# Causal attention: scores in a ring of three PSUM banks with one exponential per head, maxima in a ring of four

## The chip, the cores and the metric

One Trainium2 chip, eight cores, one program on all of them. Each core has TensorE (PE, matmuls into PSUM), ScalarE (ACT), VectorE (DVE), GpSimd (POOL) and SyncE (SP), each with its own instruction queue; they meet only through semaphores. PSUM has eight banks of 512 float columns. The metric is the time of the slowest core in microseconds (us), the median of the runs.

## The reference, cut to what matters

The model is four stages over one sequence of 2048 tokens of width 128: an oscillator layer, a mixture of experts, causal attention and six layers of windowed attention with feed-forward. Core `i` computes tokens `256*i` to `256*i+255`, with what they depend on before them. The change is in the causal attention alone:

```python
qkv = x @ W_qkv + b_qkv                       # 16 heads of 8 numbers
scores = jnp.einsum('bhqd,bhkd->bhqk', q, k) * D ** -0.5
scores = jnp.where(mask, scores, -jnp.inf)    # causal
probs = jax.nn.softmax(scores, axis=-1)
out = jnp.einsum('bhqk,bhkd->bhqd', probs, v) @ W_o + b_o
```

## The kernel before, in words

Each core holds 512 queries (four tiles of 128, of which columns 44 to 511 are needed) against 2048 keys (16 tiles of 128), for eight pairs of heads. Three products in bf16 parts stand for one in float32, so a head takes 48 to 52 rows of TensorE, and the two heads of a pair lie in its lower and upper 64 rows.

The softmax needs the maximum over the keys of each query before the exponentials. So there are two streams of work:

- Maxima (`maxima`, line 785; `part_maxima`, line 924): a matmul writes 128 queries against 512 keys into a bank ("slot"), and VectorE reduces it to one column. A pair of heads needs 32 such slots. They are reduced once more, split in three bf16 parts, turned, and copied by DMA into rows of `q_all` (`place_maxima`, line 751), so that the score matmul subtracts the maximum by itself.
- Weights (`weights`, line 812): step g takes key tile `g % 16` of pair `g // 16`; there are 128 steps. TensorE issues one filler matmul of 256 columns (`keep_busy`), then one score matmul for each head (keys by queries, 468 columns; the last four key tiles have 468, 384, 256 and 128 columns and two more matmuls that add the causal mask). ScalarE takes the exponential (line 915). Four matmuls with the values (`values`, line 832) follow once for two steps, two steps later.

The order on TensorE is written out (lines 880 to 892): weights(g), then two maxima of the next pair of heads, then on odd g the values of steps g-3 and g-2. The maxima run 12 slots and two a step ahead; with step 105 the last one is issued, and steps 106 to 127 have none. TensorE's queue is in order, so whatever it waits for holds all that stands behind.

The banks: scores of step g are in banks 0 and 1 for even g, 2 and 3 for odd g, and one ACTIVATE reads both banks of a step (`r.pairs`). The filler and the scores of g wait for `exp_done` of g-2 (line 816), since that step's banks are written again. Maxima take banks 5, 6 and 7 in turn; a pair of them waits until all slots but the one just before it are reduced (line 790, with `taken_for`, line 719). Bank 4 collects the values. The first 32 slots, before the first scores, go round seven banks.

Of the kernel before, what the change touches and what calls it, by code (L numbers as in the profile page):

```python
# [12 lines left out]
ACT = mybir.ActivationFunctionType  # L13
# [4 lines left out]
P = 128  # L18
# [68 lines left out]
def wait(engine, semaphore, value):  # L87

    if value > 0:
        engine.wait_ge(semaphore, value)  # L90
# [601 lines left out]
def causal_attention(nc, r, sem):  # L692


    banks = r.banks
    ring, acc = banks[5:8], banks[4]
    PAIRS = HEADS // 2

    MAXES = [(half, qt, kb) for qt in range(WTILES) for kb in range(BLOCKS) for half in range(2)]
# [13 lines left out]

    def slot_bank(slot):

        turns = [*banks[0:4], *ring] if slot < NM else ring
        return turns[slot % len(turns)]

    def taken_for(slot):

        return slot - 6 if slot < NM else max(NM, slot - 2)

    turned_slot, outputs_slot, used = [], [], 0
    for g in range(-1, LAST + 4):
        for k in range(maxima_by(g - 1) if g >= 0 else 0, maxima_by(g) if g >= 0 else NM + LEAD):
            used += 1
            if (k + 1) % NM == TURN and k + 1 > NM:
                turned_slot.append(used)
                used += 1
        if g == LAST_TURN:  # L730
            turned_slot.append(used)
            used += 1
        if g >= NSTEP + 4 and g % NSTEP == 4:
            outputs_slot.append(used)
            used += 1

    def turned_max(bank):
        return bank[0:24, 0:P]
# [10 lines left out]
    with nc.Block() as block:  # L749
# [31 lines left out]
        def _(pe):  # L781
# [30 lines left out]
            def weights(g):  # L812
                n, kt = g // NSTEP, g % NSTEP
                q0 = first_query(kt)

                wait(pe, sem.exp_done, g - 1)
                if kt == 0:
                    pe.wait_ge(*((sem.max_placed, 32 * n) if n > 0 else (sem.first_max_placed, 32)))
                keep_busy(banks[2 * (g % 2)])
                diag = kt >= WFIRST  # L820
                for half in range(2):
                    rows = slice(64 * half, 64 * half + ROWS)
                    mm = pe.matmul(banks[2 * (g % 2) + half][:, q0:BT], r.k_all[rows, n, kt * P:(kt + 1) * P], r.q_all[rows, n, q0:BT],  # L823
                                   start=True, stop=not diag, skip_group_check=True)
                if diag:
                    q1 = (kt - WFIRST + 1) * P
                    for half in range(2):
                        mm = pe.matmul(banks[2 * (g % 2) + half][:, q0:q1], r.ident_bf[:, :], r.causal_bf[:, 1, P - (q1 - q0):P], start=False,
                                       stop=True, skip_group_check=True)
                mm.then_inc(sem.weights_scored, 1)  # L830

            def values(j):

                n, kt0 = j // NTILE, 2 * (j % NTILE)
                pe.wait_ge(sem.exp_done, 2 * j + 2)
                if kt0 == 0:

                    wait(pe, sem.acc_copied, n)
                    if n == 0:
                        pe.wait_ge(sem.v_taken, 4)  # L840
                for strip in range(4):
                    half, kt = strip // 2, kt0 + strip % 2
                    q0 = first_query(kt)
                    v0 = (kt * HEADS + 2 * n + half) * (D_C + 1)
                    mm = pe.matmul(acc[32 * strip:32 * strip + V_COLS, q0:BT], r.v_flat[:, v0:v0 + V_COLS],  # L845
                                   r.weights[:, kt % 4, half, q0:BT],
                                   start=kt0 == 0, stop=kt0 == NSTEP - 2, skip_group_check=True)
                mm.then_inc(sem.valued, 1)
# [45 lines left out]
        @block.scalar  # L894
        def _(act):
            def copy_sums(n):
                act.wait_ge(sem.valued, (n + 1) * NTILE)

                if n > 0:
                    act.wait_ge(sem.slot_taken, outputs_slot[n - 1] + 1)  # L900
                act.wait_ge(sem.acc_cleared, 1)
                act.copy(r.acc_sb[:, FIRST_Q:], acc[:, FIRST_Q:]).then_inc(sem.acc_copied, 1)  # L902

            act.wait_ge(sem.v_cleared, 1)
            for q in range(4):
                act.wait_ge(sem.vC_made, q + 1)
                act.copy(r.v_aug[:, 4 * q:4 * q + 4, :, 0:D_C],
                         banks[(5, 6, 7, 4)[q]][:, :].rearrange("p (t h d) -> p t h d", t=4, d=D_C)).then_inc(sem.v_taken, 1)
            place_maxima(act, 0, sem.first_max_placed)
            for g in range(LAST):  # L910
                q0 = first_query(g % NSTEP)
                act.wait_ge(sem.weights_scored, g + 1)

                wait(act, sem.valued, max(0, g // 2 - 1))
                act.activation(r.weights[:, g % 4, :, q0:BT], r.pairs[g % 2][:, :, q0:BT], ACT.Exp).then_inc(sem.exp_done, 1)  # L915
                if g > NSTEP and g % NSTEP == 2:
                    copy_sums(g // NSTEP - 1)
            copy_sums(PAIRS - 1)
# [1189 lines left out]
```

## Time and profile before

| | us |
|---|---|
| median of 3 runs | 971.61 (968.89 to 974.79) |
| the profiled execution, its own time | 979.23 |
| span of its slowest core, core 1 | 976.8 |
| busy in that span: PE / DVE / ACT | 804.1 / 619.9 / 536.8 |
| exponentials of line 915, 128 of them: busy, idle before them | 109.6, 100.1 |
| reductions of line 927, 256 of them: busy, idle before them | 148.5, 56.4 |
| the first and the last exponential start at | 245.4, 441.9 |

The span runs from the first to the last instruction of a core. Busy time is counted once where instructions of an engine overlap. The idle time before a group is put down to what ended it. PE is busy for most of the span, but each stage has its own limit, so what counts here is the stretch from 245 to 443.

### The profile page before, as it was taken

How to read it: one execution, taken by the hardware profiler on the slowest of the kernel's cores; microseconds unless marked ns; L12 is line 12 of the kernel's file. 1: busy time of each engine (PE TensorE's matmuls, PEld its weight loads, DVE VectorE, ACT ScalarE, POOL GpSimd, SP SyncE). 2: the span in 40 equal slices, each digit the busy share in tenths (PEclk: the TensorE clock that was granted, in tenths of full speed). 3: DMA queues.
4: the chain of work that ended last, by engine and by line, in shares of the span. 5: the costliest groups of instructions: out<-in, count | busy, mean ns of one | idle time of the engine just before them, and what ended most of it. 6: DMA issues, size and time to landing. Idle time of an engine off the chain costs nothing. (4 is left out here: it accounts for less than half of the span.)

```text
span 976.8 us, 18332 instructions; the slowest of 8 cores (950.6 to 976.8 us)
## 1 busy us (share of the span) xinstructions
PE 804.1 (82%) x6391; PEld 439.9 (45%) x6391; DVE 619.9 (63%) x1630; ACT 536.8 (55%) x1514; POOL 207.3 (21%) x255
## 2 busy tenths in 40 slices
PE   2567799672999999996898889898889989879987
PEld 1366333320232333333455545554564556456566
DVE  4996578654777777713675576466746655664663
ACT  2311368500555555573786576566846656765782
POOL 0100100000120000000563055205503530640340
PEclk9788589755899999997999988997999798998896
DMA  4100040045100000000620161024206203410210
GB/s 116 35 1 1 10 155 0 12 66 62 25 1 1 2 2 1 2 1 10 170 68 21 41 158 42 17 77 114 53 2 162 54 17 85 108 30 17 56 29 6
DMA packets 31365, 44.63 MB, mean 46 GB/s; under 512 B 6995, under 2 KB 27062, under 8 KB 30374
## 3 DMA queue, kind: packets, MB, share of 16 engines
q1 hardware_dynamic: 29100, 42.72, 18.3%
q8 instruction: 51, 0.84, 0.4%
q10 hardware_dynamic: 1470, 0.57, 0.3%
q14 instruction: 40, 0.33, 0.1%
q0 software_dynamic: 704, 0.18, 0.1%
HBM read 20.48 MB, written 0.13 MB: 21 GB/s over the span
## 5 line engine op out<-in xcount | busy, mean ns | idle before, releaser
L927 DVE TENSOR_REDUCE part_max<-psum 128x1 f32<-128x512 f32 (+3 forms) x256 | 148.5, 635 | 56.4 <-PE psum L794 54.0
L915 ACT ACTIVATE weights<-psum 128x936 f32<-128x936 f32 (+3 forms) x128 | 109.6, 886 | 100.1 <-PE psum L823 76.5
L1298 ACT ACTIVATE probs<-psum,neg_max,q_scale 128x86 f32<-128x86 f32 (+5 forms) x320 | 130.8, 425 | 44.9 <-DVE neg_max L1380 44.8
L1351 DVE TENSOR_TENSOR products<-psum,tabs 128x464 f32<-128x464 f32 (+5 forms) x192 | 89.5, 526 | 50.1 <-ACT sq_k L1268 34.1
L1436 POOL TENSOR_TENSOR probs<-probs,inv_sums 128x344 f32<-128x344 f32 (+5 forms) x96 | 63.8, 665 | 113.1 <-DVE inv_sums L1389 77.2
L1139 PE MATMUL psum<-ys,w_qk 128*128 128x464 f32 (+5 forms) x192 | 77.7, 530 | 8.9 <-PEq L1467 6.5
L1216 PE MATMUL psum<-turned_sb,v_win 86*64 86x54 f32 (+5 forms) x1280 | 56.5, 231 | 31.2 <-DVE turned_sb L1397 30.5
L794 PE MATMUL psum<-k_all,q_all 49*128 49x512 bf16 (+3 forms) x256 | 62.4, 406 | 23.8 <-DVE part_max L927 20.4
L1151 PE MATMUL psum<-w_v,ys 128*86 128x512 f32 (+5 forms) x160 | 81.4, 634 | 0.0
L1397 DVE COPY turned_sb<-psum 86x512 f32<-86x512 f32 (+5 forms) x96 | 56.8, 591 | 30.4 <-PE psum L1201 30.2
L1216 PEld LDWEIGHTS psum<-turned_sb,v_win 86*64 86x64 f32 (+5 forms) x1280 | 50.2, 143 | 42.5 <-DVE turned_sb L1397 41.1
L1201 PE MATMUL psum<-ident,probs 128*86 128x128 f32 (+5 forms) x320 | 56.2, 292 | 15.2 <-ACT v_win L1259 10.3
L1428 POOL TENSOR_TENSOR k_sum<-products,swapped 128x464 f32<-128x464 f32 (+5 forms) x48 | 47.2, 983 | 95.3 <-DMA swapped<-products 71.4
L1298 ACT ACTIVATION_READ_ACCUMULATOR probs<-psum,neg_max,q_scale 128x1 f32 x320 | 66.1, 207 | 0.0
L845 PE MATMUL psum<-weights,v_flat 128*32 128x468 f32 (+3 forms) x512 | 61.2, 541 | 1.9 <-ACT acc_sb L902 1.9
L1201 PEld LDWEIGHTS psum<-ident,probs 128*86 128x86 f32 (+5 forms) x320 | 35.0, 139 | 40.6 <-issue 29.5
L755 POOL DMA_DIRECT2D q_all<-max_rows x14 | 7.7, 552 | 213.3 <-DVE max_rows L952 212.9
L810 PEld LDWEIGHTS psum<-mask_bf,ident_bf 128*128 128x128 bf16 x128 | 12.9, 101 | 78.9 <-issue 36.3
L578 ACT ACTIVATE scaled_exp<-psum,select 128x128 f32<-128x128 f32 x128 | 37.0, 494 | 20.6 <-DVE select L549 7.6
L810 PE MATMUL psum<-mask_bf,ident_bf 128*128 128x256 bf16 x128 | 36.8, 287 | 13.3 <-DMA q_all<-max_rows 12.9
L1389 DVE RECIPROCAL inv_sums<-sums 128x3 f32<-128x3 f32 (+1 forms) x96 | 15.9, 170 | 48.7 <-ACT probs L1298 48.4
L1307 ACT COPY attn<-psum 128x432 f32<-128x432 f32 (+11 forms) x54 | 24.6, 456 | 39.9 <-PE psum L1216 39.9
(240 smaller groups left out, 1528.3 us busy)
## 6 DMA issues: line engine op xcount, KB each, us to landing
w_qk<-in_w_qk SPq DMA_DIRECT2D x6, 1024.0 KB
swapped<-products SPq DMA_DIRECT2D x32, 116.0 KB, 2.3
swapped<-products SPq DMA_DIRECT2D x32, 108.0 KB, 2.3
swapped<-products SPq DMA_DIRECT2D x32, 98.0 KB, 2.2
w_v<-in_w_v SPq DMA_DIRECT2D x6, 512.0 KB
wo<-in_w_out SPq DMA_DIRECT2D x6, 512.0 KB
swapped<-products SPq DMA_DIRECT2D x32, 90.5 KB, 2.2
swapped<-products SPq DMA_DIRECT2D x32, 81.5 KB, 2.2
```

The lines of the kernel that those rows point to most:

```text
L794: mm = pe.matmul(bank[:, 0:keys], r.q_all[rows, m, qt * P:(qt + 1) * P], r.k_all[rows, m, kb * BT:kb * BT + keys], start=True, stop=not di ...
L845: mm = pe.matmul(acc[32 * strip:32 * strip + V_COLS, q0:BT], r.v_flat[:, v0:v0 + V_COLS], r.weights[:, kt % 4, half, q0:BT], start=kt0 == ...
L915: act.activation(r.weights[:, g % 4, :, q0:BT], r.pairs[g % 2][:, :, q0:BT], ACT.Exp).then_inc(sem.exp_done, 1)
L927: dve.tensor_reduce(r.part_max[:, half, qt, kb:kb + 1], slot_bank(slot)[:, 0:max_keys(qt, kb)], AX.X, ALU.max).then_inc(sem.slot_taken, 1)
L1139: pe.matmul(bank[:, 0:WIN - x0], r.w_qk[s][:, i, u * P:(u + 1) * P], r.ys[:, x0:WIN], start=True, stop=True).then_inc(sem.projected, 1)
L1151: pe.matmul(v_bank(j)[0:kc, :], r.ys[:, first:first + kc], r.w_v[s][:, half * BT:(half + 1) * BT], start=True, stop=True).then_inc(sem.v_m ...
L1201: mm = pe.transpose(t_ps[0:kc, g * P:(g + 1) * P], r.probs[:, n % 3, part, g * kc:(g + 1) * kc], r.ident[:, :])
L1216: mm = pe.matmul(o_ps[64 * part:64 * part + 64, c * qc:(c + 1) * qc], r.v_win[0:kc, c, head * DH:(head + 1) * DH], r.turned_sb[0:kc, part, ...
L1298: e = act.activation(r.probs[:, n % 3, part, g * kc:(g + 1) * kc], s_ps[part][:, g * kc:(g + 1) * kc], ACT.Exp, bias=r.neg_max[:, n % 2, i ...
L1351: dve.tensor_tensor(r.products[:, n % 2, j, x0:WIN], bank[:, 0:WIN - x0], r.tabs[:, s, j, x0:WIN], ALU.mult).then_inc(sem.multiplied, 1)
L1397: dve.tensor_copy(r.turned_sb[0:kc, part, 0:cols], t_ps[0:kc, 0:cols]).then_inc(sem.turned_copied, 1)
L1436: pool.tensor_tensor(probs, probs, r.inv_sums[:, n % 2, of_head(part)].unsqueeze(2).to_broadcast([P, lay.pairs, kc]), ALU.mult).then_inc(s ...
```

## The change

The four banks of the scores become three, and the fourth (bank 3) goes to the maxima. The scores are now a ring of single banks: the banks of step g are `(2g) % 3` and `(2g+1) % 3`. ScalarE issues two exponentials for a step, one for each head, each from one bank, and each counts in `exp_done`. The filler and the scores of step g wait for `2g-1` exponentials: all of step g-2 and the first of step g-1. A pair of maxima may be written while two earlier slots are still unreduced. The first 32 slots go round the same seven banks in the same order as before.

```diff
-    ring, acc = banks[5:8], banks[4]
+    score_ring, ring, acc = banks[0:3], (banks[3], *banks[5:8]), banks[4]
...
-        turns = [*banks[0:4], *ring] if slot < NM else ring
+        turns = [*score_ring, *ring] if slot < NM else ring
...
-        return slot - 6 if slot < NM else max(NM, slot - 2)
+        return slot - 6 if slot < NM else max(NM, slot - 3)
...
+    def score_bank(g, half):
+        return score_ring[(2 * g + half) % 3]
...
-                wait(pe, sem.exp_done, g - 1)
+                wait(pe, sem.exp_done, 2 * g - 1)
...
-                keep_busy(banks[2 * (g % 2)])
+                keep_busy(score_bank(g, 0))
...
-                    mm = pe.matmul(banks[2 * (g % 2) + half][:, q0:BT], r.k_all[rows, n, kt * P:(kt + 1) * P], r.q_all[rows, n, q0:BT],
+                    mm = pe.matmul(score_bank(g, half)[:, q0:BT], r.k_all[rows, n, kt * P:(kt + 1) * P], r.q_all[rows, n, q0:BT],
...
-                pe.wait_ge(sem.exp_done, 2 * j + 2)
+                pe.wait_ge(sem.exp_done, 4 * j + 4)
...
-                act.activation(r.weights[:, g % 4, :, q0:BT], r.pairs[g % 2][:, :, q0:BT], ACT.Exp).then_inc(sem.exp_done, 1)
+                for half in range(2):
+                    act.activation(r.weights[:, g % 4, half, q0:BT], score_bank(g, half)[:, q0:BT], ACT.Exp).then_inc(sem.exp_done, 1)
```

Here is ScalarE from the first exponential to the first copy of the summed values, before (the shapes are partitions x heads x queries; xN stands for N rows alike):

```order
L915 ACTIVATE weights<-psum 128x2x468 [waits weights_scored] x4
L915 ACTIVATE weights<-psum 128x2x468 [waits valued,weights_scored] x9
L915 ACTIVATE weights<-psum 128x2x384 [waits valued,weights_scored]
L915 ACTIVATE weights<-psum 128x2x256 [waits valued,weights_scored]
L915 ACTIVATE weights<-psum 128x2x128 [waits valued,weights_scored]
L915 ACTIVATE weights<-psum 128x2x468 [waits valued,weights_scored] x3
L902 COPY acc_sb<-psum 128x468 [waits acc_cleared,valued]
```

And here is ScalarE in the changed kernel, where the first pair of heads ends and the second begins:

```order
L919 ACTIVATE weights<-psum 128x384 [waits valued,weights_scored]
L919 ACTIVATE weights<-psum 128x384
L919 ACTIVATE weights<-psum 128x256 [waits valued,weights_scored]
L919 ACTIVATE weights<-psum 128x256
L919 ACTIVATE weights<-psum 128x128 [waits valued,weights_scored]
L919 ACTIVATE weights<-psum 128x128
L919 ACTIVATE weights<-psum 128x468 [waits valued,weights_scored]
L919 ACTIVATE weights<-psum 128x468
```

Each ACTIVATE has become two, of half the columns; the first of them carries the waits, so it starts when the scores of both heads are there, and the second waits for nothing.

TensorE's instructions stand in the same order in both kernels. This is an even and an odd step at full width in the kernel before, with the values that follow (the first waits of L810 and L794 are the ones whose numbers change):

```order
L810 MATMUL psum<-mask_bf,ident_bf 128x256 [waits exp_done]
L823 MATMUL psum<-q_all,k_all 128x468 x2
L794 MATMUL psum<-k_all,q_all 128x512 [waits slot_taken] x2
L810 MATMUL psum<-mask_bf,ident_bf 128x256 [waits exp_done]
L823 MATMUL psum<-q_all,k_all 128x468 x2
L794 MATMUL psum<-k_all,q_all 128x512 [waits slot_taken] x2
L845 MATMUL psum<-weights,v_flat 32x468 [waits acc_copied,exp_done]
```

Nothing moved here: the wait of L810 asks for half a step more of the exponentials, that of L794 for one reduction less.

## Rows read from the trace of the kernel before

**Rows 1.** The cores: span and mean granted clock of TensorE.

```profile
core 1: 976.8 us, clock 0.890
...
die 0 (median of its cores): 957.7 us, clock 0.907
```

**Rows 2.** Stretches of core 1: busy us by engine, PEclk, DMA share, GB/s.

```profile
243.00:253.00 10.00, 8.54 (x35) 1.77 (x35) 4.71 (x8) 3.95 (x5) 0.00 (x0) 0.50 0.38 65
300.00:400.00 100.00, 91.76 (x651) 30.45 (x651) 76.03 (x155) 54.03 (x66) 4.33 (x8) 1.00 0.01 1
418.00:443.00 25.00, 23.84 (x195) 7.97 (x187) 2.02 (x9) 18.08 (x23) 1.08 (x2) 1.00 0.01 1
```

**Rows 3.** Timeline, steps 102 and 103: start, length, engine, group [idle before <-releaser].

```profile
412.15 0.28 PE L810 MATMUL psum<-mask_bf,ident_bf 128*128 128x256 bf16 x1
412.36 0.37 PE L823 MATMUL psum<-q_all,k_all 52*128 52x468 bf16 x2
412.57 0.38 PE L794 MATMUL psum<-k_all,q_all 49*128 49x512 bf16 x2
412.77 1.79 ACT L915 ACTIVATE weights<-psum 128x936 f32<-128x936 f32 x2 [1.37 <-PE psum L823]
412.88 0.28 PE L810 MATMUL psum<-mask_bf,ident_bf 128*128 128x256 bf16 x1
412.98 2.48 DVE L927 TENSOR_REDUCE part_max<-psum 128x1 f32<-128x512 f32 x4 [1.06 <-PE psum L794]
...
413.73 0.39 PE L794 MATMUL psum<-k_all,q_all 49*128 49x512 bf16 x2 [0.26 <-DVE part_max L927]
414.05 0.99 PE L845 MATMUL psum<-weights,v_flat 128*32 128x468 f32 x8
414.98 0.28 PE L810 MATMUL psum<-mask_bf,ident_bf 128*128 128x256 bf16 x1
```

**Rows 4.** Waits from 253 to 418: total us, times, longest.

```profile
PEld psum L794 <- DVE part_max L927: 23.4, 51, 0.6
...
PE psum L794 <- DVE part_max L927: 10.3, 39, 0.4
```

**Rows 5.** Groups by shape, 245 to 444: xcount | busy, mean ns | idle before.

```profile
L927 DVE TENSOR_REDUCE part_max<-psum 128x1 f32<-128x512 f32 x172 | 108.5, 685 | 51.1 <-PE psum L794 50.7
L915 ACT ACTIVATE weights<-psum 128x936 f32<-128x936 f32 x104 | 95.7, 952 | 87.4 <-PE psum L823 76.5 <-PE psum L828 10.8
...
L915 ACT ACTIVATE weights<-psum 128x512 f32<-128x512 f32 x8 | 4.8, 598 | 10.3 <-PE psum L828 10.3
...
L902 ACT COPY acc_sb<-psum 128x468 f32<-128x468 f32 x8 | 4.4, 549 | 1.0 <-PE psum L845 1.0
...
L915 ACT ACTIVATE weights<-psum 128x256 f32<-128x256 f32 x8 | 3.1, 384 | 1.9 <-PE psum L828 1.9
```

**Rows 6.** Timeline, the two steps 124 and 125, without maxima.

```profile
438.39 0.28 PE L810 MATMUL psum<-mask_bf,ident_bf 128*128 128x256 bf16 x1
...
439.00 0.27 PE L810 MATMUL psum<-mask_bf,ident_bf 128*128 128x256 bf16 x1
439.19 1.66 ACT L915 ACTIVATE weights<-psum 128x936 f32<-128x936 f32 x2 [0.34 <-PE psum L828]
```

**Rows 7.** Timeline, the two steps 120 and 121, without maxima.

```profile
434.47 0.28 PE L810 MATMUL psum<-mask_bf,ident_bf 128*128 128x256 bf16 x1
...
434.99 0.28 PE L810 MATMUL psum<-mask_bf,ident_bf 128*128 128x256 bf16 x1
```

**Rows 8.** Timeline, the last copy of the sums and the matmul that waits for it.

```profile
443.24 0.55 ACT L902 COPY acc_sb<-psum 128x468 f32<-128x468 f32 x1 [1.00 <-PE psum L845]
...
443.84 1.07 PE L856 MATMUL psum<-strip_sum,acc_sb 128*128 128x18 f32 x8 [0.68 <-ACT acc_sb L902]
```

**Rows 9.** Timeline, the fillers that open steps 2 and 4, at the lower clock.

```profile
247.52 0.42 PE L810 MATMUL psum<-mask_bf,ident_bf 128*128 128x256 bf16 x1
...
251.91 0.40 PE L810 MATMUL psum<-mask_bf,ident_bf 128*128 128x256 bf16 x1
```

More of the change, by code:

```diff
@@ L827, in weights @@
                     for half in range(2):
-                        mm = pe.matmul(banks[2 * (g % 2) + half][:, q0:q1], r.ident_bf[:, :], r.causal_bf[:, 1, P - (q1 - q0):P], start=False,
+                        mm = pe.matmul(score_bank(g, half)[:, q0:q1], r.ident_bf[:, :], r.causal_bf[:, 1, P - (q1 - q0):P], start=False,
                                        stop=True, skip_group_check=True)
```

## The prediction

> **What bounds the kernel now.** I read the cores first. Core 1 is the slowest of the profiled execution, so its trace is the one read here; its mean clock is 0.890 against 0.907 for its die's median [rows 1]. That gap does not come from the stage of the change, as the next view shows. The stretches by time say that in the attention's main part, 300 to 400, TensorE's granted clock is 1.00 (2.4 GHz) and PE is busy 91.8 of 100 us, DVE 76.0 and ACT 54.0; in the last part, where no maxima are left, PE is busy 23.8 of 25 us and ACT 18.1 [rows 2]. So TensorE sets the pace in both, nearly alone in the last part, and with a wait in the first.
>
> Which wait that is shows in the timeline of one even and one odd step at full width [rows 3]. The filler (L810) opens step 102 at 412.15, the one of step 103 stands at 412.88, 0.73 later, and the one of step 104 at 414.98, 2.10 later. The two steps take 2.83 us. Inside them PE waits once: its filler and scores of step 103 are through at about 413.31 (0.21 for the filler and 0.21 for the scores, as in step 102), and the next pair of maxima starts only at 413.73, because the first of the two slots before must be reduced. DVE began at 412.98, one reduction lasts 0.685 [rows 5], so it ended at 413.66 and PE went on 0.07 later. That is 0.42 us lost from start to start; the idle time in the row, 0.26, is smaller because it counts from the modelled end of the scores. The view of waits counts 39 of these with 10.3 us of idle PE, a mean of 0.26, so the pair shown is typical, and 12 more in which only the weight load waited [rows 4]. ScalarE is not waited for in these rows: its two exponentials end together at 414.56.
>
> **What the fourth maxima bank takes away.** A pair of maxima may now be written while two slots are unreduced, so the wait at 413.31 goes. 39 waits of 0.42 are 16.4 us. The 12 small ones are worth between nothing and 0.16 (0.42 less 0.26) each, I take 1. The first steps, before 253, and the matmul that turns the maxima wait on the same count and give about 1 more. Sum: -18.5, with bounds of -16.5 and -20. VectorE doesn't become the bound: four reductions back to back take 2.48 with the last one's length, so they come every (2.48 - 0.685) / 3 = 0.60, and four need 2.4 us of a pair of steps that will last 2.9.
>
> **What the three score banks add.** The filler of step g waits for the first exponential of g-1, where it waited for the whole of g-2, long done. The filler is ahead of the scores, the maxima and the values on TensorE's queue, so all of them wait. From the filler of an even step g to that of g+1, the chain is now:
> - filler to scores 0.21 and scores to the start of the exponential 0.41 (412.15, 412.36, 412.77 [rows 3]);
> - the exponential of 128x468, not in the trace. Rows on either side: 384 ns for 256 columns and 598 for 512; on the line through 256 and 936 (952 ns) each column costs (952 - 384) / 680 = 0.835 ns, and 468 columns make 561. The copy of 128x468 out of PSUM on the same engine took 549 [rows 5]. I take 0.56; the bounds are 0.50 and 0.60;
> - from its end to TensorE 0.06: the last copy ended at 443.79 and the matmul that waited for it began at 443.84 [rows 8]. DVE to PE above was 0.07.
>
> That makes 1.24 in place of 0.73: +0.51. Two maxima (0.31, from 412.57 to 412.88) are all the work that stands between, and they already lie inside the 0.73. In the odd step that follows, four value matmuls (0.92, from 414.05 to 414.98) and two maxima lie behind the scores; the exponential ends inside them and nothing is added. That the scores' signal is given once for both heads means that the first exponential can't start earlier than the old one did.
>
> Over two steps this is 0.21 + 0.41 + 0.56 + 0.06, then 0.21 + 0.21 + 0.31 + 0.92 without a wait, together 2.89 against 2.83. The two edits nearly cancel.
>
> There are 53 even steps with maxima (0 to 104), eight to a head pair. Five are like this one. One holds the eight matmuls of L856 between the two fillers, 1.07 us from first to last [rows 8], which covers the exponential: nothing added. Two have the causal mask, where the filler is 0.80 ahead of the exponential's start (438.39 to 439.19) and 0.61 ahead of the next filler [rows 6]; two maxima make that 0.61 about 1.0, and the new chain is 0.80 + 0.56 + 0.06 = 1.42: +0.4 with 468 columns, +0.2 with 256. A head pair adds 5 x 0.51 + 0.6 = 3.15, and 53 / 8 of them add 20.9. Against -18.5 the main part costs +2.4.
>
> **The last 22 steps.** Here there are no maxima and so nothing to gain. The fillers of steps 120 and 121 are 0.52 apart (434.47, 434.99 [rows 7]) and will be 1.24 apart: +0.72. Of the 11 even steps six are like this, 4.3 us; four have the mask, two at +0.81 (1.42 against 0.61) and two with 256 columns, whose exponential is 0.18 shorter, at +0.63, 2.9 us; one holds L856 and adds nothing. About 0.7 comes off where TensorE waited for ScalarE or for a copy anyway. Sum: +6.5.
>
> ScalarE does more, 128 further instructions, but not enough to bind. Two exponentials back to back now take 1.79, so they come every 0.84, 0.11 less than one lasts; two halves will come in 2 x (0.56 - 0.11) = 0.90 a step, where a step lasts 1.24 or more. Copies of the sums (L902) start up to 0.1 later, which costs nothing where TensorE is late itself, and their wait shrinks a little: -0.4.
>
> **The sum** is -18.5 + 20.9 + 6.5 - 0.4 = +8.5 us. Against the profiled execution, 979.2 with a span of 976.8, this makes 987.7. That execution is 7.6 above the median of the runs, mainly by clock outside this stage, so I add the 8.5 to the median: 971.6 + 8.5 = 980.1. Whatever comes after the stage waits for its end and moves with it.
>
> **Rivals.**
>
> *TensorE's clock falls.* The new pauses make PE less busy: about 0.5 us more of 1.5 to 2 in the last part. The row at 418 holds 1.00 with PE busy 95%, and 300 to 400 holds it with 92%, pauses of 0.42 included; from 243 to 253 the clock is 0.50 [rows 2], and two steps took 251.91 - 247.52 = 4.39 instead of 2.83 [rows 9]. Ten us at that level hold 2.3 pairs of steps instead of 3.5, a loss of some 3.5 us. A later rise at the start, or one fall of some 15 us, makes the sum +13 to +14, 985; swinging all the way might cost +40. Against it: the filler is there to keep TensorE busy, the pauses are 0.5 us each, and the ones of 0.42 did not disturb the clock. The Trainium skill, in "TensorE: Matmul & The Clock Gate", section "A second HAM failure mode: psum-queue depth-cycling", tells of a kernel whose TensorE paused briefly between groups of matmuls while it went round PSUM banks, and whose clock went up and down for it. By that page this change should do the same; the rows of 300 to 400, with just such pauses and a clock of 1.00, speak against it so far. Chance 0.10.
>
> *The pause is smaller than the chain says.* If the first half's signal comes when the next one may start (0.11 before its end), or a half lasts 0.50, each of about 56 even steps that wait saves 0.06 to 0.11: 3.4 to 6.2 us, and the sum is +2.5 to +5, 975. The rows for a copy and for two smaller exponentials speak against it; chance 0.16.
>
> *Only the ring of maxima counts, and the kernel gets faster.* If the filler were never held, for instance because the exponential's first half is done before two maxima are through, the -18.5 would stand alone: 953. It decides from an exponential of under 0.05 us (0.73 less 0.21, 0.41 and 0.06). A mixed form needs the removed waits at their upper bound, -20, and an exponential of 0.40: 20.9 and 6.5 fall by 9 together, and the sum is -2. Chance 0.04 for anything under zero by that mechanism.
>
> *The change has no hold on the time* because another engine or a transfer ends this stage: PE's share of 92 and 95% leaves no room for that; chance 0.02, 971.6.
>
> **How the numbers follow.** The forecast has the remaining 0.68, with its own range of +4.5 to +12 (0.06 on 56 exponentials either way is 3.4; the removed waits 1.5 to 2). A measurement here tells a difference from none at about 0.5%, 4.9 us. Forecast: 0.60 of its 0.68 above that. With the clock's 0.10 and 0.06 of the small pause, slower gets 0.76; within 0.5% are the other 0.08 of the forecast, 0.10 of the small pause and 0.02 of no hold, 0.20 in all; faster keeps 0.04. The range of 8 in 10 goes from 974, where the small pause begins, to 987, which holds one fall of the clock.
>
> **What would show it.** In the changed kernel's trace: the idle time of L797 (maxima) before DVE part_max near zero, where it was 10.3 and 23.4; a filler that waits for ACT in nearly every even step, with 1.24 between the fillers of an even and an odd step and 1.65 to the next; exponentials of 128x468 at 0.56; the last maxima within 3 us of where they were, seen from the first exponential, and the last exponential 8 to 9 us later. If the last maximum comes 10 us or more earlier, the filler isn't held and the forecast is wrong. If the granted clock is below 1.00 between 255 and 440, the second case is at work.

## The result and the profile after

The changed kernel takes 1009.8 us (median of 7 runs, 1000.5 to 1021.0) against 971.1 before (7 runs, 964.3 to 977.1). The ratio is 1.039, with a 95% interval of 1.033 to 1.044: slower by 38.8 us, where 8.5 were forecast, and far outside the range of 974 to 987.

The page of the changed kernel (its slowest core; line, engine, operation, xcount | busy us, mean ns | idle before it, releaser):

```profile
L931 DVE TENSOR_REDUCE part_max<-psum 128x1 f32<-128x512 f32 (+3 forms) x256 | 150.6, 634 | 82.5 <-PE psum L797 75.7
L919 ACT ACTIVATE weights<-psum 128x468 f32<-128x468 f32 (+3 forms) x256 | 121.2, 526 | 123.3 <-PE psum L826 93.3
...
L797 PE MATMUL psum<-k_all,q_all 49*128 49x512 bf16 (+3 forms) x256 | 69.7, 458 | 13.3 <-DVE part_max L931 7.5
...
L813 PE MATMUL psum<-mask_bf,ident_bf 128*128 128x256 bf16 x128 | 40.4, 316 | 35.5 <-ACT weights L919 20.8
```

L931 and L919 answer to L927 and L915 of the table of before. ScalarE is busy 11.6 us more, VectorE 2.1. What grew is waiting: both now wait longer for TensorE's matmuls, and TensorE's filler (L813) waits 20.8 us for the exponentials (L919). The mean matmul of the maxima (L797) lasts 458 ns and was 406 before. The work is the same, so this points at the clock: two such matmuls of 512 columns lie in 0.38 us at a clock of 1.00 [rows 3] and in 0.63 at 0.50 (core 0 of before, in its first steps).

That page is of an execution in which one die ran slower than the other (its cores 0 and 1 had a granted clock of 0.81 for 149 and 145 us after the exponentials), and such executions are left out of the ratios here, so I read a second profile of the same kernel, 1002.6 us, whose two dies are alike. Its cores:

```profile
core 3: 963.1 us, clock 0.906
core 4: 973.0 us, clock 0.897
...
core 7: 999.8 us, clock 0.863
die 0 (median of its cores): 969.6 us, clock 0.901
die 1 (median of its cores): 969.9 us, clock 0.901
```

The median core is about 12 us above that of before (957.7 for die 0 [rows 1]), but the slowest one is 30 above the median, and the metric is the slowest. So there are two questions: what all cores lose, and what core 7 loses.

**What all cores lose.** Core 4 of this execution, its exponentials and reductions (duration min/median/max, first and last start):

```profile
L919 ACT ACTIVATE weights<-psum x256: 272/556/596, 238.4 to 442.7; 128x468 f32<-128x468 f32 x104, 128x384 f32<-128x384 f32 x8, 128x256 f32<-128x256 f32 x8, 128x128 f32<-128x128 f32 x8
...
L931 DVE TENSOR_REDUCE part_max<-psum x256: 282/682/698, 199.4 to 410.8; 128x1 f32<-128x512 f32 x104, 128x1 f32<-128x128 f32 x8, 128x1 f32<-128x256 f32 x8, 128x1 f32<-128x384 f32 x8
```

The reductions of before, on its core 1, whose exponentials start from 245.4 to 441.9:

```profile
L927 DVE TENSOR_REDUCE part_max<-psum x256: 280/682/693, 206.0 to 417.8; 128x1 f32<-128x512 f32 x104, 128x1 f32<-128x128 f32 x8, 128x1 f32<-128x256 f32 x8, 128x1 f32<-128x384 f32 x8
```

From the first to the last exponential (from here on "the stage") it is 442.7 - 238.4 = 204.3 us, against 441.9 - 245.4 = 196.5 before: +7.8. The last reduction starts 410.8 - 238.4 = 172.4 after the first exponential; before it was 417.8 - 245.4 = 172.4 too. So the part with maxima costs nothing and the last 22 steps cost 7.8 us.

Steps 102 and 103 in the timeline of core 4, in answer to [rows 3]:

```profile
405.08 0.28 PE L813 MATMUL psum<-mask_bf,ident_bf 128*128 128x256 bf16 x1
405.30 0.37 PE L826 MATMUL psum<-q_all,k_all 52*128 52x468 bf16 x2
405.50 0.38 PE L797 MATMUL psum<-k_all,q_all 49*128 49x512 bf16 x2
405.71 1.01 ACT L919 ACTIVATE weights<-psum 128x468 f32<-128x468 f32 x2 [1.18 <-PE psum L826]
405.92 2.53 DVE L931 TENSOR_REDUCE part_max<-psum 128x1 f32<-128x512 f32 x4 [1.06 <-PE psum L797]
406.32 0.28 PE L813 MATMUL psum<-mask_bf,ident_bf 128*128 128x256 bf16 x1 [0.44 <-ACT weights L919]
...
407.06 0.99 PE L848 MATMUL psum<-weights,v_flat 128*32 128x468 f32 x8
407.98 0.28 PE L813 MATMUL psum<-mask_bf,ident_bf 128*128 128x256 bf16 x1
```

The fillers are 1.24 apart and then 1.66, where they were 0.73 and 2.10. The wait for a reduction is gone, and the second filler waits for ScalarE. [Rows 4] had the maxima matmul waiting for a reduction, 23.4 us as its weight load saw it and 10.3 as the matmul did. On this core no such line is left from 247 to 411. The filler waits for an exponential instead (total us, times, longest):

```profile
PEld psum L813 <- ACT weights L919: 71.7, 94, 0.9
...
PE psum L813 <- ACT weights L919: 17.2, 45, 0.4
```

**What core 7 loses.** Its exponentials start from 240.8 to 473.0, a stage of 232.2 us, 27.9 longer than core 4's with the same instructions:

```profile
L919 ACT ACTIVATE weights<-psum x256: 273/557/597, 240.8 to 473.0; 128x468 f32<-128x468 f32 x104, 128x384 f32<-128x384 f32 x8, 128x256 f32<-128x256 f32 x8, 128x128 f32<-128x128 f32 x8
```

The stretches by time tell why; first core 7, then core 4 (busy us of PE, PEld, DVE, ACT, POOL; then PEclk):

```profile
243.00:253.00 10.00, 9.53 (x41) 1.72 (x40) 5.63 (x10) 4.45 (x9) 0.00 (x0) 0.50 0.16 31
253.00:300.00 47.00, 45.26 (x199) 10.34 (x196) 24.21 (x46) 18.66 (x39) 7.32 (x6) 0.50 0.00 0
300.00:325.00 25.00, 24.19 (x109) 5.19 (x106) 13.28 (x27) 9.53 (x22) 1.14 (x2) 0.50 0.01 1
328.00:440.00 112.00, 99.64 (x728) 32.26 (x726) 86.88 (x172) 67.10 (x142) 4.34 (x8) 1.00 0.01 1
```

```profile
247.00:253.00 6.00, 5.21 (x38) 1.31 (x37) 4.57 (x9) 3.71 (x9) 0.00 (x0) 1.00 0.00 0
253.00:300.00 47.00, 42.07 (x307) 13.92 (x307) 36.75 (x75) 27.97 (x62) 8.46 (x8) 1.00 0.01 1
```

Core 7 did not leave the lower level (1.2 GHz) until after 325, some 85 us into the stage; in the same 47 us it did 199 matmuls where core 4 did 307. Before, all eight cores had the higher clock within 8.1 us of the first exponential. Three profiles of the changed kernel, 24 cores, show five such cores: two, two and one, with stages of 216 to 232 us. The rest lie between 203 and 211. One such core among eight is enough for the metric.

The cores at 209 to 211 have a third loss, a fall in the last steps. Core 3 of the second profile, stage 210.8:

```profile
405.00:417.00 12.00, 8.86 (x68) 2.73 (x67) 1.04 (x6) 7.61 (x18) 1.08 (x2) 1.00 0.01 2
418.00:437.00 19.00, 16.99 (x72) 4.40 (x72) 0.43 (x2) 8.94 (x18) 0.00 (x0) 0.50 0.00 0
```

PE was busy 74% from 405 to 417, the part with the pauses and no maxima, and then had 19 us at the lower level. Twelve of the 24 cores fell like this for 17 us or more.

### The profile page after: what moved, and what is told of

Same layout as the page of the kernel before. It is cut to its first block and busy times, and to the rows that moved or that the text cites. A ratio compares the mean times of both kernels' runs of the same rounds, so it can differ in the third digit from the quotient of the medians.

```text
span 1005.5 us, 18460 instructions; the slowest of 8 cores (960.4 to 1005.5 us)
## 1 busy us (share of the span) xinstructions
PE 834.5 (83%) x6391; PEld 446.3 (44%) x6391; DVE 622.4 (62%) x1630; ACT 548.1 (55%) x1642; POOL 206.7 (21%) x255
## 5 line engine op out<-in xcount | busy, mean ns | idle before, releaser
L931 DVE TENSOR_REDUCE part_max<-psum 128x1 f32<-128x512 f32 (+3 forms) x256 | 150.6, 634 | 82.5 <-PE psum L797 75.7
L919 ACT ACTIVATE weights<-psum 128x468 f32<-128x468 f32 (+3 forms) x256 | 121.2, 526 | 123.3 <-PE psum L826 93.3
L1220 PE MATMUL psum<-turned_sb,v_win 86*64 86x54 f32 (+5 forms) x1280 | 58.6, 238 | 27.7 <-DVE turned_sb L1401 27.2
L797 PE MATMUL psum<-k_all,q_all 49*128 49x512 bf16 (+3 forms) x256 | 69.7, 458 | 13.3 <-DVE part_max L931 7.5
L848 PE MATMUL psum<-weights,v_flat 128*32 128x468 f32 (+3 forms) x512 | 74.1, 644 | 0.9 <-ACT acc_sb L905 0.9
L813 PE MATMUL psum<-mask_bf,ident_bf 128*128 128x256 bf16 x128 | 40.4, 316 | 35.5 <-ACT weights L919 20.8
L813 PEld LDWEIGHTS psum<-mask_bf,ident_bf 128*128 128x128 bf16 x128 | 13.3, 104 | 122.0 <-ACT weights L919 84.4
L1205 PE MATMUL psum<-ident,probs 128*86 128x128 f32 (+5 forms) x320 | 58.9, 303 | 9.4 <-ACT v_win L1263 6.7
L826 PE MATMUL psum<-q_all,k_all 52*128 52x468 bf16 (+3 forms) x256 | 52.6, 408 | 0.0
```

Of the source, the lines that this page charges most:

```text
L797: mm = pe.matmul(bank[:, 0:keys], r.q_all[rows, m, qt * P:(qt + 1) * P], r.k_all[rows, m, kb * BT:kb * BT + keys], start=True, stop=not di ...
L919: act.activation(r.weights[:, g % 4, half, q0:BT], score_bank(g, half)[:, q0:BT], ACT.Exp).then_inc(sem.exp_done, 1)
L931: dve.tensor_reduce(r.part_max[:, half, qt, kb:kb + 1], slot_bank(slot)[:, 0:max_keys(qt, kb)], AX.X, ALU.max).then_inc(sem.slot_taken, 1)
L1205: mm = pe.transpose(t_ps[0:kc, g * P:(g + 1) * P], r.probs[:, n % 3, part, g * kc:(g + 1) * kc], r.ident[:, :])
L1220: mm = pe.matmul(o_ps[64 * part:64 * part + 64, c * qc:(c + 1) * qc], r.v_win[0:kc, c, head * DH:(head + 1) * DH], r.turned_sb[0:kc, part, ...
```

## The experiments

My theory after the result: the pause that the new wait puts into every even step costs its 8 us as forecast, and also keeps TensorE so little occupied that in the opening its clock stays low on some cores, and falls in the last steps. The rivals: that twice as many exponentials cost the time; that the going round of banks disturbs the clock; that the time is lost elsewhere, by chance.

**Two exponentials, nothing else.** The kernel before, with its banks and its waits:

```diff
-                act.activation(r.weights[:, g % 4, :, q0:BT], r.pairs[g % 2][:, :, q0:BT], ACT.Exp).then_inc(sem.exp_done, 1)
+                for half in range(2):
+                    act.activation(r.weights[:, g % 4, half, q0:BT], banks[2 * (g % 2) + half][:, q0:BT], ACT.Exp).then_inc(sem.exp_done, 1)
...
-                wait(pe, sem.exp_done, g - 1)
+                wait(pe, sem.exp_done, 2 * g - 2)
```

> The banks and waits of the kernel before; only each exponential is two, one per head. Theory (the later wait of the filler makes the pauses, and these keep TensorE's clock at its lower level): ScalarE is busier by some 10 us but nobody waits for it, 0 to +1.5 us against before, and the clock rises within 25 us of the first exponential on every core, as before. Rival (the doubled exponentials on ScalarE themselves cost the time): +5 us or more. Rival (the clock trouble comes with the bank cycling): no trouble here either.

Measured: 1.010 of before (1.002 to 1.020). Six cores have a stage of 197.3 to 197.5, +1.0 us, and their clock rises as early as before. Two have 203; their clock fell for 10 to 14 us where the maxima end. So ScalarE's extra work costs 1 us by itself, as a stage, and the first rival falls. The two falls show that the last steps can lose the clock without the new pause. Where the rest of the 1% lies is not shown: the profiled execution took 968.5 us, less than the median of before.

**The later wait, with three maxima banks.** As above, with one number changed:

```diff
-                wait(pe, sem.exp_done, 2 * g - 2)
+                wait(pe, sem.exp_done, 2 * g - 1)
```

> As the run with two exponentials, with the filler and scores of step g held until the first exponential of g-1 is done; maxima keep three banks, scores their four. Theory: the pause of 0.5 us in every even step is here, so the clock stays at 0.5 for long stretches at the start of the stage on several cores, and the whole is +25 to +50 us against before, about the changed kernel's time. At full clock the stage is 8 to 14 us longer than before: while TensorE waits for ScalarE, VectorE catches up, and the wait for a maxima bank nearly vanishes even with three banks. Rival (the rings of three and four banks disturb the clock): clock as in the kernel before, +8 to +14 us. Rival (my sum, where the fourth bank is worth 18 us by itself): stage at full clock +27 us.

Measured: 1.020 of before (1.011 to 1.029), some 19 us where the theory gave 25 to 50. At the high clock, but for about 3 us in the last steps, the stage is 207.7 us, +11.2, inside the 8 to 14. The last reduction starts 175.9 after the first exponential on core 7 (first and last start of the reductions below; its first exponential is at 240.6):

```profile
L928 DVE TENSOR_REDUCE part_max<-psum x256: 281/681/693, 201.2 to 416.5; 128x1 f32<-128x512 f32 x104, 128x1 f32<-128x128 f32 x8, 128x1 f32<-128x256 f32 x8, 128x1 f32<-128x384 f32 x8
```

With four banks it was 172.4. So, once TensorE pauses for ScalarE, the fourth maxima bank is worth 3.5 us and not 18.5: the wait that it removes would mostly have vanished by itself. No core stayed low in the opening, which the theory had asked for and which is what the rival of the rings gave; the last steps fell back for 17 us on three cores and for 48 on a fourth.

**The same once more**, for that count:

> Two exponentials and the later wait with three maxima banks once more, for a second profile. At full clock the stage is 207.7 us again. Open is whether this kernel too keeps the lower clock in its opening on some core, as the changed kernel did on two of eight in each profile: with the pauses as the cause alone, I expect one or two cores over 220; if none is in 16, the fourth maxima bank takes part, since it lets TensorE's work stand in another pattern.

Measured: stages of 207.7 to 216.2, and again no core stayed low in the opening, none in 16. By my expectation the fourth bank would then take part. The rows speak against that reading. The opening of core 0 of this run, then of core 1 of the first profile of the changed kernel, one of the five that stayed low:

```profile
240.79 0.40 PE L810 MATMUL psum<-mask_bf,ident_bf 128*128 128x256 bf16 x1 [0.23 <-ACT weights L916]
241.12 0.57 PE L823 MATMUL psum<-q_all,k_all 52*128 52x468 bf16 x2
...
242.46 0.42 PE L810 MATMUL psum<-mask_bf,ident_bf 128*128 128x256 bf16 x1
```

```profile
233.40 0.40 PE L813 MATMUL psum<-mask_bf,ident_bf 128*128 128x256 bf16 x1 [0.23 <-ACT weights L919]
233.73 0.57 PE L826 MATMUL psum<-q_all,k_all 52*128 52x468 bf16 x2
...
235.07 0.42 PE L813 MATMUL psum<-mask_bf,ident_bf 128*128 128x256 bf16 x1
```

Filler to filler 1.67 in both, the same pause of 0.23. TensorE does the same work at the same distances; what differs is when the stage begins, measured from the clock's last fall to the first exponential. By the records of the clock four of the five low cores began 49.5 or 49.6 us after it, and none of the 19 others did (the nearest 49.4 and 49.7). The fifth began at 42.8, and three at 42.9 were not held. No core of late_wait in two profiles began at either moment; the nearest are 49.9 and 43.5. So the moment takes part, and these 16 cores are no test of the pause or of the fourth bank. Whether the bank takes part stays open. Nor did a core of the kernel before begin there in its profile (43.6 to 43.8 and 50.0 to 50.2); one of two_exps began at 49.6 and was not held.

**The filler ahead of the wait.** In the changed kernel the filler waits as before and only the scores wait for the new number:

```diff
-                wait(pe, sem.exp_done, 2 * g - 1)
+                wait(pe, sem.exp_done, 2 * g - 2)
...
                 keep_busy(score_bank(g, 0))
+                wait(pe, sem.exp_done, 2 * g - 1)
```

> The changed kernel with the filler ahead of the wait: it waits for 2g-2 exponentials (long done) and only the scores for 2g-1. Theory: the filler is off the chain (1.24 becomes 1.03 from scores to scores), TensorE pauses 0.3 us instead of 0.5; at full clock the stage is 2 to 5 us shorter than before. Whether 0.3 us of pause still lets the clock rise is what the run tells: if it does on all cores, 0.99 to 1.00 of before; if not, 1.01 to 1.03. Rival (the clock trouble has nothing to do with the pauses): spread of spans over the cores as in the changed kernel, +20 us or more.

Measured: 0.998 of before (0.994 to 1.003). Seven cores have a stage of 192.3 to 192.6, -4.0; one has 204.0 with a late rise and a fall. The 256 filler columns moved from behind the wait into the pause take 12 us off the changed kernel's 204.4, and most of its clock trouble. The moment doesn't explain that: three of the seven cores began at 49.5 or 49.6, where four cores of the changed kernel stayed low, and had the higher clock within 8.5 us. This supports the theory from the side of the pauses.

**A larger filler, behind the wait.** `BUSY = 512` for `BUSY = 256` in the changed kernel:

> The changed kernel with a filler of 512 columns instead of 256, still behind the wait: 0.107 us more of work in each of 128 steps at the higher clock, 0.21 at the lower, pauses as in the changed kernel. Theory (clock by how busy TensorE is): the clock rises early on all cores; stage about 22 us longer than before, +20 to +26 us on the whole, with all cores alike. Rival (the filler's size is of no matter to the clock): the changed kernel's spread and 14 us or more on top, +50 us.

Measured: 1.025 of before (1.016 to 1.034). All eight stages are 216.2 to 216.5, none with a fall. On core 7:

```profile
233.00:238.00 5.00, 4.77 (x21) 0.93 (x24) 2.98 (x6) 2.58 (x6) 0.00 (x0) 0.50 0.45 89
242.00:300.00 58.00, 52.24 (x355) 15.51 (x354) 42.26 (x84) 32.43 (x69) 8.46 (x8) 1.00 0.01 1
...
415.00:448.00 33.00, 26.41 (x179) 7.75 (x178) 2.79 (x10) 20.62 (x45) 1.08 (x2) 1.00 0.01 1
```

The stage is 20 us longer than before and 12 longer than the changed kernel's at high clock, and yet the whole, 1.025 of before, is no slower than the changed kernel's 1.039. The two intervals just meet.

**A smaller filler.** `BUSY = 128`, in the changed kernel and in the one before:

> The changed kernel with a filler of 128 columns instead of 256. At full clock its stage would be 7 us shorter than the changed kernel's 204, about 197. Theory (the clock of a core stays low when TensorE's pauses outweigh its work; 512 columns had no such core in 8, 256 had four in 16): most of the eight cores stay at the lower clock for tens of us in the opening, stages of 220 us or more, the whole above the changed kernel's. Rival (which core stays low is chance that the filler doesn't bear on): one to three cores of eight, others at 197.

> The kernel before with a filler of 128 columns. Theory: without the wait in the even steps TensorE's pauses are short even so, and the stage is up to 4 us shorter or the same (VectorE takes the time) with an early rise on most cores. Rival (the filler alone decides, pauses or not): as many cores with a low clock as in the changed kernel with 128 columns.

Measured: the changed kernel with 128 columns took 1005.2 us. Only core 4 has the 196.7 that the high clock gives. Core 2 rises as early but falls later (207.1), five have 205 to 212 and core 7 has 231.6; these six stayed low for 32 us of the stage or more. Most cores are late, as the theory had it, but for less time: only one has the 220 us that I had expected of them. Cores 4 and 7:

```profile
245.00:258.00 13.00, 11.64 (x89) 3.65 (x85) 10.43 (x23) 7.14 (x17) 5.96 (x6) 1.00 0.01 2
```

```profile
245.00:258.00 13.00, 12.53 (x56) 2.20 (x54) 8.36 (x18) 5.13 (x11) 0.68 (x2) 0.50 0.00 0
258.00:300.00 42.00, 40.61 (x188) 10.33 (x190) 22.76 (x44) 17.46 (x37) 7.78 (x7) 0.50 0.01 1
300.00:314.00 14.00, 13.54 (x68) 2.74 (x60) 7.29 (x12) 5.59 (x13) 0.00 (x0) 0.50 0.00 0
```

The kernel before with 128 columns has stages of 195.6 to 197.2 on all eight, rises early on all, and falls for 3 to 7 us here and there: 973.6 us. So the small filler alone doesn't hold the clock down in the opening, and neither do the pauses with a large one; a small filler with the pauses does, on six of eight cores, a middle one on five of 24, and a large one on none of eight. The six owe something to the moment: four of them began 49.5 us after the fall. A fifth began at 50.1, where the middle filler was never late.

**A larger filler in the opening and the last steps only**, in the changed kernel, and then in the opening only:

```diff
-                keep_busy(score_bank(g, 0))
+                keep_busy(score_bank(g, 0), 2 * BUSY if g < 8 or g >= 104 else BUSY)
```

> The changed kernel with a filler of 512 columns in steps 0 to 7 and from step 104 on, 256 in all others. Theory: the clock rises within 12 us of the first exponential on all cores and doesn't fall in the last steps; the added columns cost 8 x 0.2 and 24 x 0.1 = 4 us, so the stage takes 207 to 209 us on every core, and the whole is +11 to +17 us against before, some 25 us less than the changed kernel. Rival (chance or the bank order decides on the clock): single cores with long stretches at the lower level as in the changed kernel, +35 us.

> The changed kernel with a filler of 512 columns in steps 0 to 7 alone. Theory (two separate weak places of the clock, the opening and the last steps): the opening costs 1.2 us and no core stays at the lower clock past 12 us; the last steps fall back for 3 to 20 us on several cores as in the changed kernel, so stages of 205 to 212 us. Rival (one cause for both, mended by either): stages of 205.5 on all cores. Rival (the opening was good luck when both were changed): a core with 225 us or more.

Measured: with both, 1.010 of before (1.006 to 1.014), and stages of 206.5 to 206.9 on all eight cores. This is the changed kernel without its clock trouble, at 2.4 us for the filler columns: +9.5 us of the 38.8 are left. The slowest core of each of the changed kernel's seven executions has a mean clock of 0.841 to 0.867; of the eleven executions with both fillers ten have 0.883 to 0.906 (the eleventh, 1046.4 us, has 0.787). With the opening alone, one execution of 988.2 us, the stages are 204.1 to 204.5 on all eight, and the last steps don't fall either. (Six of its cores had a clock of 0.81 for 144 to 151 us after the stage, so its whole time says little.) Core 0 in the last steps:

```profile
414.00:426.00 12.00, 9.46 (x76) 2.83 (x68) 1.62 (x7) 7.04 (x16) 1.08 (x2) 1.00 0.01 2
426.00:444.00 18.00, 13.85 (x103) 4.65 (x101) 0.43 (x2) 13.01 (x27) 0.00 (x0) 1.00 0.00 0
```

I had expected a fall, as all 24 cores of the changed kernel but two had one of at least 3 us. So my theory of two separate weak places is wrong; a shift of the work by about 1 us in the opening was enough to spare the last steps. How is open.

Nor is it the moment that spares the opening. At the lower clock 512 columns last 0.61 us and 256 last 0.40, so the first exponential comes some 0.2 us later behind the larger filler, and what was 49.5 or 49.6 is now about 49.7 or 49.8. Eleven of the 24 cores of busy512, kick and kick_start began at 49.6 to 49.8, and all had the higher clock within 8.4 us.

**The changed kernel a second and a third time:**

> The changed kernel once more, for a second profile of all eight cores. Theory (pauses keep the clock low): every core whose clock rises early takes 204 us from the first to the last exponential, with the last maxima 172.5 after the first exponential; some cores stay at the lower clock far past the usual 8 to 11 us and take 10 to 30 us more, and this is where the slowest core's time is. Rival (the lost time is spread over the later stages, which the change doesn't touch): the stage takes 204 to 211 us on all cores and the slowest core is slow after it.

> The changed kernel a third time, for the count of cores that stay low in the opening. By the two profiles so far, two of eight each: I expect 1 to 4 of 8 with a stage of 220 us or more, and the slowest core among them. If none, the two profiles overstated it and the slowest core's loss must be sought in the last steps and after the stage.

Measured: 1002.6 and 989.9 us. The first is shown above and came as expected. In the third profile one core rose late, with a stage of 216.4, and the slowest core is another, with 209.4 and a slow rest, 1 us above it. So I was wrong to expect a core of 220 us or more there, and the slowest one among the late ones; by that expectation this execution's loss, the least of the kernel's nine, lies in the last steps and after the stage. A core at 226 or 232 us makes the large losses, and one is not always there.

**The waits taken apart.** The filler and the first head's scores wait for 2g-2 exponentials, only the second head's scores for 2g-1:

```diff
-                wait(pe, sem.exp_done, 2 * g - 1)
+                wait(pe, sem.exp_done, 2 * g - 2)
...
                 for half in range(2):
                     rows = slice(64 * half, 64 * half + ROWS)
+                    if half == 1:
+                        wait(pe, sem.exp_done, 2 * g - 1)
```

> The changed kernel with the waits taken apart: the filler and the first head's scores of step g wait for 2g-2 exponentials, only the second head's scores for 2g-1. Theory (the price is what stands behind the wait): filler and first scores leave the chain, the pause in an even step falls from 0.5 to about 0.2 us. The last maxima are 10 us nearer the first exponential than before (162), the last steps still lose 3 to 4 us, stage 189 to 191 us against 196.4. The clock has less to complain of than with the filler alone ahead: -4 to -8 us against before on the whole. Rival (the fourth maxima bank is worth nothing once TensorE has pauses): stage not under 192.

Measured: 1.004 of before (1.000 to 1.007), slower than expected. The last reduction starts 163.0 us after the first exponential, -9.4 as forecast. But seven cores fell for 24 us where the maxima end and had stages of 200.1 to 200.4. The eighth rose 7 us later than they and did not fall: 194.3. Core 0:

```profile
400.00:420.00 20.00, 19.21 (x134) 6.32 (x130) 8.77 (x20) 13.27 (x29) 1.08 (x2) 1.00 0.01 1
421.00:444.00 23.00, 22.56 (x91) 5.75 (x91) 0.43 (x2) 11.19 (x23) 0.00 (x0) 0.50 0.00 0
```

PE reads 96% busy ahead of that fall, and 98% from 300 to 400. That is a warning on the reading: the ends of matmuls are modelled, so pauses of 0.2 us don't show in the busy share, and the share doesn't tell whether the clock will hold: here it fell behind 96%, and in kick_start it held with 79 and 77%.

**The same with the larger filler in the opening and the last steps:**

> The run with the waits taken apart, with the filler of 512 columns in steps 0 to 7 and from 104 on. Theory: the fall of 24 us at the lower clock that seven of eight cores had from about 175 us into the stage goes, and with it 10 us less 2.5 for the larger filler; stage 191 to 193 us on all cores, -3 to -6 us against before on the whole. Rival (the fall comes from the change of the work's pattern where the maxima end, whatever the filler): stage 200 again.

Measured: 0.998 (0.993 to 1.002). Stages of 193.3 to 193.8 on all eight; the fall is gone. The stage is 2.8 us shorter than before, and the whole, -2 us, just missed the 3 to 6 that I expected. After the stage six cores of the profiled execution had a granted clock of 0.81 for 138 to 152 us. Core 3 in such a stretch:

```profile
810.00:880.00 70.00, 64.29 (x634) 40.43 (x633) 43.12 (x122) 45.07 (x161) 28.95 (x37) 0.81 0.28 77
```

**Aimed at beating both.** The same waits up to step 106; from step 107 on, with no maxima left, bank 3 goes back to the scores, which have four banks again and wait for 2g-2; larger filler in steps 0 to 7 and 104 to 115:

```diff
     def score_bank(g, half):
+        if g >= PAIRED:
+            return ((banks[2], banks[0]), (banks[1], banks[3]))[g % 2][half]
         return score_ring[(2 * g + half) % 3]
...
-                    if half == 1:
+                    if half == 1 and g < PAIRED:
                         wait(pe, sem.exp_done, 2 * g - 1)
```

> Aimed at beating both: waits taken apart as above, and from step 107, when no maxima are left, scores take four banks again, so nothing in the last 21 steps waits for the exponentials of the step before; filler of 512 columns in steps 0 to 7 and 104 to 115. Theory: last maxima 163 to 164 us after the first exponential (172.4 before), last steps 24 to 26 us as before, stage 187.5 to 190 us on all cores, 0.990 to 0.995 of before. Rival (VectorE or a bank hand-over takes the gain): 192 us or more.

Measured: 0.990 of before (0.985 to 0.995), 967.2 us. All eight stages are 188.6 to 189.0, -7.6. Core 0, with a last reduction 163.6 after the first exponential and 25.1 us for what follows:

```profile
L928 ACT ACTIVATE weights<-psum x256: 271/556/594, 239.4 to 428.1; 128x468 f32<-128x468 f32 x104, 128x384 f32<-128x384 f32 x8, 128x256 f32<-128x256 f32 x8, 128x128 f32<-128x128 f32 x8
...
L940 DVE TENSOR_REDUCE part_max<-psum x256: 277/681/693, 200.3 to 403.0; 128x1 f32<-128x512 f32 x104, 128x1 f32<-128x128 f32 x8, 128x1 f32<-128x256 f32 x8, 128x1 f32<-128x384 f32 x8
```

The idea of the change, one maxima bank more for one score bank less, does pay; its waits and its last steps made it lose.

## Why the prediction was wrong, point by point

- **The chain of the even step: right.** 1.24 from filler to filler was forecast, and steps 102 and 103 have 1.24 and 1.66. An exponential of 128x468 lasts 0.560 us, forecast 0.56.
- **The fourth maxima bank, -18.5, and the later wait, +20.9: near as a sum, no prices by themselves.** The wait that goes and the wait that comes lie in the same two steps and hide each other. The prediction took the bank's 18.5 with the old waits in place, and the 20.9 with the wait for a reduction already gone. Late_wait takes them in the other order and finds +3.5 for the later wait and -3.5 for the bank behind it. The sum was forecast as +2.4 for the part with maxima and came out as 0.0. No run has the bank alone, so the 18.5 is not measured.
- **The last 22 steps: nearly right.** +6.5 forecast; +7.8 measured, with some 3 us at the lower clock in them. In kick_start, without a fall, they take 30.8 against 24.1, +6.7.
- **The sum: right for a core whose clock behaves.** 204.3 against 196.5, +7.8, for 8.5 forecast; 1.010 in the run with the larger filler.
- **TensorE's clock: the step that failed.** I gave it a chance of 0.10 and a price of 5 us, for "a later rise at the start, or one fall of some 15 us"; the +40 beside it was for a clock that swings all the way, which no core did, and had no chance of its own. Five of 24 cores had their clock late, by up to some 80 us, at up to 28 us each. And 12 of 24 fell in the last steps for more than the 3.4 us that most of the others show, ten of them for 17 to 20 us at a cost of 5 to 6.5. I argued from rows at the higher level, 92% busy with pauses of 0.42 and a clock of 1.00, that the pauses were harmless. But the stage opens at the lower level, and of that the rows of before had only a case without pauses [rows 2, 9]. What keeps a high clock is no evidence that it will rise. The sign that I had named for this case, a clock below 1.00 between 255 and 440, came. The page that I weighed there, the Trainium skill's "TensorE: Matmul & The Clock Gate", section "A second HAM failure mode: psum-queue depth-cycling", was on the right side: short pauses between groups of matmuls did make the clock worse. The form was another: the clock of the kernel told of there went up and down, and here it rose up to 79 us late and fell once in the stage. The round of banks alone does not do it: with the banks unchanged, a larger filler or one put into the pause removed all of it or nearly all (busy512, kick, filler_first).
- **Slowest of eight: left out.** I priced a late clock for one core and multiplied by its chance as if there were one core. With five of 24, at least one of eight has it in some 85 of 100 executions (1 - (19/24)^8, an estimate that takes the cores as independent). The median core rose by 12 us and the slowest by 39.

## What to carry to other kernels

When a wait goes away and another comes in the same loop, neither has a price of its own: follow one round of the loop with both, since each hides the other. A wait at the head of an in-order queue costs whatever stands behind it, so move what doesn't need it ahead of it; for the filler alone that turned +8 us into -4. And where a stage opens with TensorE at its lower clock, price a new pause there for the slowest of the cores: it may cost nothing on six of them and 28 us on the seventh.

## What the runs showed of the hardware

- A core held TensorE's lower clock for the first 85 us of the stage while the profile had PE busy 95 to 97% (9.53 of 10, 45.26 of 47, 24.19 of 25), with pauses of about 0.2 us every other step. With 256 more filler columns, in all steps or in the first eight, no core of 24 did (busy512, kick, kick_start), eleven of them at the moment at which the held ones began.
- The same kernel on the same chip has cores that rise at once and cores that rise 79 us later. It goes closely with the moment at which the stage begins after the clock's last fall: in the changed kernel it was held at 49.5 and 49.6 us and not at 49.4 and 49.7, and in one more core at 42.8, not at 42.9. What lies behind that is open, as is the fall at the end of the maxima, which a small shift in the opening removed.
- In five of the 16 profiles (after, after_third, kick_start, filler_half_kick, late_wait_again) some cores have a third granted clock, 0.81, after the stage, for 44 to 295 us in all. In the profile of after, core 0 had it for 149 us and took 536.9 us from the last exponential on; core 4, with as much time at 0.50 and none at 0.81, took 524.1. The one profile of the kernel before has none of it, but an execution of that kernel without a trace, 980.7 us, has mean clocks of 0.853 to 0.863 on one die and 0.899 to 0.923 on the other. Whether the change has a part in it wasn't tried.
